# First expert layer: a 32-row fp32 block per expert in column tiles, and a sweep in place of branches

### Which function is being tuned?

```python
x = x + 0.5 * ffn(layernorm(x))          # first expert layer
x = x + attention(layernorm(x))          # 16 heads, 1024 keys per sequence
x = x + 0.5 * ffn(layernorm(x))          # second expert layer, same weights

# ffn: 8 experts, D = 512, H = 352, the best 2 of 8 per token, weights normalised
probs = softmax(h @ router_w.T); vals, idx = top_k(probs, 2)
for gup, dp, cw in experts:
    gate, up = split(h @ gup.T)          # each 352 wide
    acc += cw * (silu(gate) * up @ dp.T)
```

### What does the change do?

The first layer loses its nested branches. Each expert has three unconditional blocks, in the order third (rows 256 to 287, the "short" block of 32 rows), first, second. The short block uses the weights as they were loaded, in fp32, without splits: gate and up in three column tiles of 32 (by parts of H), the down projection in four (by parts of D). Its result lies in four partition groups, is moved by four DMAs into a 32 x 512 tile and scattered from there. If any expert's count exceeds 288, a sweep behind one branch at the end of the layer computes the blocks 2 to 7 of all experts, with semaphores of its own; the sweep of the second layer gets semaphores of its own too, and the additions that stood for skipped blocks are gone.

```diff
-            always = 2 if m == 0 else 1
-            plain = [(m, e, k) for e in range(experts) for k in range(always)]
-            chain = [[(m, e, k) for k in range(always, kb)] if m == 0 and j == always - 1 else []
-                     for e in range(experts) for j in range(always)]
+            plain = [(m, e, k) for e in range(experts) for k in ((2, 0, 1) if m == 0 else (0,))]
+            sweep = [(m, e, k) for e in range(experts) for k in range(2 if m == 0 else 1, kb)]
...
+            y_short = pair[0:SHORT, 0, :, :]
+            rowsT_short = pair[:, 1, 0, 0:KC * SHORT].rearrange("p (c t) -> p c t", t=SHORT)
+            actsT_short = pair[:, 1, 1, 0:HT * SHORT].rearrange("p (c t) -> p c t", t=SHORT)
...
-            def level(i, rest, b, before):
...
-                _, e, k = rest[0]
-                with engine.If(held[e] > k * P):
-                    front(rest[0])
-                    finish(b, before, [])
-                    middle(rest[0], b)
-                    level(i, rest[1:], rest[0], b)
-                with engine.Else():
-                    finish(b, before, [])
-                    step(i, b, rest)
...
+            for i in range(len(plain) + 1):
+                before = plain[i - 1] if i else None
+                start(i, before)
+                finish(i, before)
+            with engine.If(most > MOST[m]):
+                engine.wait_ge(y_copied, blocks.n[plain[-1]])
+                for n, b in enumerate(blocks.sweep[m]):
+                    sweep(n, b)
...
+            e, part = divmod(i, 3)
+            if part == 0:
+                return None, (0, range(DN_CHUNKS)) if i == 0 else None
+            gu = (e + 1, (EARLY, LATE)[part - 1])
+            return gu, (e + 1, range(part - 1, part)) if e + 1 < NE else None
...
+            def move_short(b):
+                e, slot = b[1], blocks.slot[b]
+                sp.wait_ge(y_copied, blocks.n[b])
+                if e >= 2:
+                    sp.wait_ge(short_out, 16 * (e - 1))
+                for j in range(SHORT_PARTS):
+                    sp.dma_start(y_short[:, e % 2, j * P:(j + 1) * P], y_sb[j * SHORT:(j + 1) * SHORT, slot, 0:P]).then_inc(short_moved, 16)
...
-                        if i % 2 == 0 and i // 2 + 2 < NE + 2:
-                            load_gu(i // 2 + 2)
-                        if i % 2 and i // 2 + 2 < NE:
-                            load_dn(i // 2 + 2)
+                        e, part = divmod(i, 3)
+                        if part == 1 and e + 2 <= NE or e == NE:
+                            load_gu(min(e + 2, NE + 1))
+                        if part == 2:
+                            if e + 2 < NE:
+                                load_dn(e + 2)
+                            move_short(blocks.plain[0][3 * e])
...
+            def scatter_short(b):
+                m, e, k = b
+                pool.wait_ge(short_moved, 16 * SHORT_PARTS * (e + 1))
+                nc.gpsimd.indirect_dma_start(
+                    out=y_rows, out_offset=bass.IndirectOffsetOnAxis(ap=result_row[0:SHORT, e, k:k + 1], axis=0),
+                    in_=y_short[:, e % 2, :], in_offset=None, bounds_check=CHOSEN * TOK - 1, oob_is_err=False
+                ).then_inc(short_out, 16)
...
+                for c in chunks:
+                    for j in range(HT):
+                        part = slice(j * SHORT, (j + 1) * SHORT)
+                        width = min(P, H - j * P)
+                        to = ps[part, GATE_BANK + blocks.bank[b], 0:2 * P].rearrange("p (g h) -> p g h", h=P)[:, :, 0:width]
+                        mm = pe.matmul(to, rowsT_short[:, c, :], both[:, 2 * c:2 * c + 2, j * P:j * P + width],
+                                       start=c == 0, stop=c == KC - 1, tile_position=(0, j * SHORT))
...
+                    for c in range(HT):
+                        rows_used = min(P, H - c * P)
+                        for j in range(D // P):
+                            mm = pe.matmul(ps[j * SHORT:(j + 1) * SHORT, Y_BANK, 0:P], actsT_short[0:rows_used, c, :],
+                                           dn_raw[0:rows_used, item % 2, c * D + j * P:c * D + (j + 1) * P],
+                                           start=c == 0, stop=c == HT - 1, tile_position=(0, j * SHORT))
```

More of the change, by code:

```diff
@@ L350, in macaron_block @@
         y_out = [sem(f"y_out{n}") for n in range(2)]
-        own_dma = {b: sem("own_dma_%d_%d_%d" % b) for b in blocks.behind_branch}
-        own_y_stored = sem("own_y_stored")
+        short_moved, short_out = sem("short_moved"), sem("short_out")
+        sweeps = [Sweep(lambda name: sem(f"sweep{m}_{name}")) for m in range(len(TILES))]
         pair_in = [sem(f"pair_in{n}") for n in range(2)]
@@ new lines, in wait_rows_in, with run_blocks @@
+        def wait_rows_in(engine, b):
+            engine.wait_ge(rows_in[blocks.rows_slot[b]], 16 * blocks.rows_uses[b])
+        def run_blocks(engine, m, begin, start, finish, sweep, most=None):
+            plain = blocks.plain[m]
+            begin(plain)
+            if most is None:
+                engine.wait_ge(counts_ready, m + 1)
+                most = load_count(engine, NE)
+            for i in range(len(plain) + 1):
[6 more added lines that the diff above has]
+                    sweep(n, b)
@@ L527, in stack_head, with per_expert @@
+        def per_expert(m):
+            return len(blocks.sweep[m]) // NE
         def stack_head(engine, g, h, done, cols=slice(0, TOK)):
@@ L754, in start, with finish, run, sweep @@
                 return run
-            def front(b):
-                if b not in [bs[0] for bs in blocks.chain[0] if bs]:
-                    gather(b)
-            def finish(b, before, left_out):
-                if before and before not in blocks.kept:
-                    scatter(before)
-            def sweep(b):
-                gather(b)
-                scatter(b)
+            def finish(m):
+                def run(i, before):
+                    if before and not blocks.short(before) and before not in blocks.kept:
+                        scatter(before)
+                    if m == 0 and i % 3 == 2:
+                        scatter_short(blocks.plain[0][i - 2])
+                return run
+            def sweep(m):
+                lane = sweeps[m]
+                def run(n, b):
+                    _, e, k = b
+                    pool.wait_ge(lane.marked, 2)
+                    if n:
+                        pool.wait_ge(lane.rows_full, n)
+                    nc.gpsimd.indirect_dma_start(
+                        out=rows[:, 3, :], out_offset=None, in_=h_rows,
+                        in_offset=bass.IndirectOffsetOnAxis(ap=token_row[:, e, k:k + 1], axis=0)).then_inc(lane.rows_in, 16)
+                    pool.wait_ge(lane.y_copied, n + 1)
+                    to = beyond_row[:, e:e + 1] if m == 0 and k == 2 else result_row[:, e, k:k + 1]
+                    nc.gpsimd.indirect_dma_start(
+                        out=y_rows, out_offset=bass.IndirectOffsetOnAxis(ap=to, axis=0), in_=y_sb[:, 2, :], in_offset=None,
+                        bounds_check=CHOSEN * TOK - 1, oob_is_err=False).then_inc(lane.y_out, 16)
+                return run
             def lower(j, all_cols, c, done):
@@ L931, in skip_sweep, with front @@
-            def skip_sweep():
-                b, n = blocks.sweep[1][0], len(blocks.sweep[1])
-                skip(blocks.sweep[1])
-                advance(act, acts_hi, blocks.nb[b] - 1, n)
-                advance(act, y_copied, blocks.nb[b] - 1, n)
-                advance(act, gu_hi_done, GU_SWEEP * GU_CHUNKS, NE * GU_CHUNKS)
-                advance(act, dn_hi_done, DN_SWEEP * DN_CHUNKS, NE * DN_CHUNKS)
+            def front(b):
+                if blocks.short(b):
+                    return
+                act.wait_ge(rows_full, blocks.n[b])
+                if blocks.slot_free[b]:
+                    act.wait_ge(up_full, blocks.n[blocks.slot_free[b]])
+                nc.scalar.activation(rowsT_hi[:, blocks.slot[b], :], ps[:, ROWS_BANK, :], ACT.Copy).then_inc(rows_hi, 1)
@@ new lines, in gate @@
+            def gate(b):
+                bank = blocks.bank[b]
+                if blocks.bank_free[b]:
+                    act.wait_ge(acts_done, blocks.n[blocks.bank_free[b]])
+                if blocks.short(b):
+                    act.wait_ge(up_full, blocks.n[b])
+                    nc.scalar.activation(silu[0:HT * SHORT, bank, 0:P], ps[0:HT * SHORT, GATE_BANK + bank, 0:P],
+                                         ACT.Silu).then_inc(silu_done, 1)
+                else:
+                    act.wait_ge(gate_full, blocks.n_whole[b])
+                    nc.scalar.activation(silu[:, bank, :], ps[:, GATE_BANK + bank, 0:H], ACT.Silu).then_inc(silu_done, 1)
@@ new lines, in back_acts, with back_y @@
+            def back_acts(b):
+                if blocks.short(b):
+                    return
+                act.wait_ge(acts_full, blocks.n[b])
+                if blocks.n[b] > 1:
```

(103 more changed lines are left out.)

558 lines of the change are left out of this document (244 added, 314 removed).

### What did one profiled run look like?

One profiled execution on the slowest core, in us unless ns is written; L12 is line 12 of the kernel. 1 busy time (PEld: TensorE's weight loads), 2 busy tenths in 40 slices (PEclk: granted clock), 3 DMA queues, 4 the chain that ended last, 5 costly groups with the idle time before them and its releaser, 6 DMA issues. The chain is left out here.

```text
span 527.9 us, 7540 instructions; the slowest of 8 cores (511.8 to 527.9 us)
## 1 busy us (share of the span) xinstructions
PE 417.6 (79%) x2618; PEld 334.3 (63%) x2618; DVE 324.5 (61%) x698; ACT 223.6 (42%) x351; POOL 123.9 (23%) x129
## 2 busy tenths in 40 slices
PE   4826497999779999556599999997878785889684
PEld 4516386988669889346488764654444474878572
DVE  4773545645346453359926249486877746899656
ACT  2705243544325543423421634435247224785740
POOL 0003021332213312111410014143343603263300
PEclk9775887999879999968989998999799888899979
DMA  7993644726257104175734601306400512799721
GB/s 210 293 289 88 208 139 158 191 78 176 90 182 245 67 26 142 45 241 155 107 80 121 169 0 45 78 1 173 177 2 18 204 40 39 194 292 314 250 91 46
DMA packets 20385, 72.08 MB, mean 137 GB/s; under 512 B 3870, under 2 KB 5534, under 8 KB 17744
## 3 DMA queue, kind: packets, MB, share of 16 engines
q1 hardware_dynamic: 15968, 58.89, 37.6%
q0 software_dynamic: 4336, 12.19, 8.6%
HBM read 54.69 MB, written 9.96 MB: 122 GB/s over the span
## 5 line engine op out<-in xcount | busy, mean ns | idle before, releaser
L1079 DVE TENSOR_TENSOR gu_lo<-gu_raw,gu_hi 128x704 fp32r<-128x704 f32 (+1 forms) x69 | 65.8, 986 | 17.4 <-ACT gu_hi L832 17.0
L731 POOL DMA_INDIRECT y_rows<-y_sb,result_row x26 | 27.9, 1073 | 130.9 <-ACT y_sb L910 104.7
L721 POOL DMA_INDIRECT rows<-h_rows,token_row x27 | 30.3, 1122 | 110.0 <-DVE result_row L1217 77.5
L832 ACT ACTIVATE gu_hi<-gu_raw 128x704 fp32r<-128x704 f32 (+1 forms) x76 | 53.4, 753 | 3.3 <-DMA gu_raw<-w_gu 3.3
L1278 DVE TENSOR_TENSOR rowsT_lo<-ps,rowsT_hi 128x512 fp32r<-128x512 f32 x28 | 19.3, 689 | 56.1 <-ACT rowsT_hi L885 56.1
L1530 PE MATMUL ps<-dn_hi,actsT_hi 128*128 128x512 f32 x84 | 29.0, 458 | 31.2 <-issue 19.6
L1530 PE MATMUL ps<-gu_hi,rowsT_hi 128*128 128x352 f32 x224 | 52.6, 359 | 0.4 <-issue 0.4
L910 ACT ACTIVATE y_sb<-ps 128x512 f32<-128x512 f32 x28 | 16.7, 597 | 81.8 <-PE ps L1530 65.6
L1043 ACT ACTIVATE pair<-ps 128x1024 f32<-128x1024 f32 x32 | 32.7, 1025 | 36.1 <-PE ps L1815 35.7
L1530 PE MATMUL ps<-gu_lo,rowsT_hi 128*128 128x352 f32 x224 | 47.2, 334 | 0.0
L1405 DVE TENSOR_REDUCE block_max<-ps 128x4 f32<-128x512 f32 x64 | 41.7, 685 | 8.4 <-PE ps L1775 8.1
(11 more groups left out here) (166 smaller groups left out, 812.8 us busy)
## 6 DMA issues: line engine op xcount, KB each, us to landing
gu_raw<-w_gu SPq DMA_DIRECT2D x16, 1408.0 KB
dn_raw<-w_dn SPq DMA_DIRECT2D x16, 768.0 KB
pair<-y_rows SPq DMA_DIRECT2D x10, 512.0 KB, 4.2
gu_raw<-w_attn SPq DMA_DIRECT2D x4, 1024.0 KB
kst<-kT_hi SPq DMA_DIRECT2D x24, 128.0 KB, 2.4
x_sb<-x SPq DMA_DIRECT2D x4, 512.0 KB, 7.6
h_rows<-h_sb SPq DMA_DIRECT2D x6, 256.0 KB, 8.8
kst<-kT_lo SPq DMA_DIRECT2D x12, 128.0 KB, 2.4
```

Source lines behind the costliest of these rows:

```text
L721: nc.gpsimd.indirect_dma_start(out=rows[:, slot, :], out_offset=None, in_=h_rows, in_offset=bass.IndirectOffsetOnAxis(ap=token_row[:, e, k ...
L731: nc.gpsimd.indirect_dma_start(out=y_rows, out_offset=bass.IndirectOffsetOnAxis(ap=result_row[:, e, k:k + 1], axis=0), in_=y_sb[:, slot, : ...
L832: nc.scalar.activation(gu_hi[:, j % 2, cols], gu_raw[place][:, cols], ACT.Copy).then_inc(gu_hi_done, 1)
L1079: v.tensor_tensor(gu_lo[:, j % 2, cols], gu_raw[raw_place(j)[0]][:, cols], gu_hi[:, j % 2, cols].bitcast(F32), ALU.subtract).then_inc(gu_l ...
```

### How fast was the old version?

| what | before |
|---|---|
| time, median of 3 runs | 527.67 us (526.01 to 529.77) |
| span of the profiled execution, slowest core (core 2) | 527.9 us, of 511.8 to 527.9 us |
| TensorE busy | 417.6 us (79%) |
| VectorE busy | 324.5 us (61%) |
| ScalarE busy | 223.6 us (42%) |
| GpSimd busy | 123.9 us (23%) |
| whole blocks run, both layers (rows subtracted at L1278) | 28 on cores 0 to 3, 27 on cores 4 to 7 |
| core 2, 64 to 84 us: TensorE, VectorE, ScalarE busy | 16.81, 9.60, 8.28 us of 20 |
| core 2, 184 to 204 us: the same | 19.12, 10.64, 9.61 us of 20 |

### What did the forecast say?

TensorE was taken to bound the first expert layer; 58 us removed less 28 us for short blocks and 6 us for handoffs and loads gave a 24 us gain, likeliest time 504 us, range 492 to 520 us.

### Did it help?

New time over old: 0.9514, so faster.

The changed kernel takes 501.6 us, median of 5 runs, against 527.67 us before (5 runs measured beside it, 525.76 to 529.77 us). The ratio is 0.9514, 95% interval 0.9475 to 0.9554: 26 us faster. One of the five runs, 532.94 us, fell in a state in which four of the cores are granted a lower clock, and is not part of the ratio.

What follows compares the result with a forecast made beforehand.

Steps and rivals of the forecast that it cites:

- TensorE sets the pace of the first layer, at 6.70 us for a whole block: First expert layer: TensorE runs blocks without a gap, 6.70 us each in steady stretches; VectorE and ScalarE have slack.
- Taken out: 27 us for four third blocks that ran, 20 us of gaps read as the price of branches, 11 us of low clock, 58 us in all: First layer, core 2: four third blocks 27 us, issue gaps 19.6 us, low clock about 11 us leave TensorE's path.
- Put in: eight short blocks at 3.5 us, 28 us, and 6 us for handoffs and loads: First layer: eight short blocks always run, 28 us, plus 6 us for less-hidden gathers, copies and later attention weight loads.
- the 6 us: First layer: allowance for row gathers and engine copies with less time to hide, and attention weights loaded nearer layer end.
- The later parts stay as they are: Behind the first layer: unchanged apart from a jump over the longer sweep; most of the layer's gain reaches the end.
- The slow side: First-layer sweep: an expert over 288 tokens means 48 whole blocks at 6.70 us or more, about 830 us; slower 0.10.

### Why was the prediction right, and which term missed?

The forecast was 504 us, range 492 to 520; measured were 501.6 us. The main cause of the gain: eight branches per core over long unused code had put gaps and low clock into TensorE's stream, worth some 27 us of the first layer on core 2, the slowest, and four third blocks that ran took another 27 us; the change takes both out and puts in eight cheap short blocks for 32 us. These are the steps of the forecast.

**TensorE sets the pace of the first layer, at 6.70 us for a whole block.** The pace holds: after the change TensorE still goes through the steady part of the layer without a gap but for about 1 us per expert. The price holds too. With a whole third block in every expert and no branches the layer ended at 223.3 us, without third blocks at 170.0 us (means of the eight cores): 53.4 us for eight, 6.7 us each. Core 2 alone, the last of the eight in the first of these runs, gives 7.2 us.

**Taken out: 27 us for four third blocks that ran, 20 us of gaps read as the price of branches, 11 us of low clock, 58 us in all.** The main cause of the measured gain is here, and the reading was right. The kernel before, with its third blocks never run, took 516.88 us with the branches kept and 475.21 us when the same condition was one that is decided while the program is built: 41.7 us for eight experts' branches on all engines and the same work. So such branches do cost tens of microseconds, but this is not their price in the kernel before, where four of the eight jumps of core 2 went over one block less. With third blocks never run and the branches decided at build time, the first layer ended at 170.8 us on core 2, in the kernel before at 224.75 us. Those 54 us are what the change takes out there, 4 us less than the sum said: 27 us of third blocks at 6.7 us, and 27 us of branches and what follows them, against 31 us in the forecast. The kernel with eight whole third blocks and no branches gives the same: on the four cores of the first sequence it ends the layer 0.5 us later than the kernel before although it runs four blocks more, which puts the branches at 26 us. How much of that is gap and how much low clock no run separates; the eight gaps of core 2 ahead of down projections in the kernel before are 22.6 us.

The mechanism is the length of the jump. One branch per expert, on TensorE alone and over 480 matmuls that never run, made the changed kernel 31 us slower (537.36 us, 1.0101 of before), or about 4 us per jump, with gaps up to 3.7 us on the slowest core and products at 1.62 us instead of 0.9 us behind one of them. On core 2 the gaps were 21.3 us of the 31.7 us by which the layer ended later; longer products behind them fit the rest. Over 16 matmuls it cost nothing (502.99 us), and the queue that carries instructions had 14 packets fewer (29, against 43 with the long jump and 27 in the changed kernel). The packets stand at the gaps: with the long jump, on the slowest core, one starts 2.6 to 2.8 us ahead of the first product behind each of the eight jumps. In the kernel before, on core 2, one starts 2.6 to 3.0 us ahead of the product behind each of the eight gaps, the longest (7.3 us, from 57.8 us, packet at 62.5 us, product at 65.1 us) as well as the shortest (0.9 us, from 192.1 us, packet at 190.2 us, product at 193.0 us). So the gaps are waits for instructions, and those that the waits view puts down to a weight split are no exception. The Trainium skill, "Runtime: NRT & Kernel Launch", section on instruction fetch mechanics, says that an engine's instruction memory is refilled in 16 KiB blocks of 256 instructions, and that a branch to a target outside the two blocks at hand must wait for the target's block to be fetched. The packets here are of that size (0.70 MB in 43), and the traces agree: 14 packets more and gaps of 1.0 to 3.7 us with the long jump, no time lost with the short one. The Trainium skill, "Advanced Engine Details and Errata", section Control Flow Timing, puts a compare-and-branch at about 108 ns: by that, as an estimate, eight would cost under 1 us, and the run over 16 matmuls agrees.

The length of the gap is another matter: it depends on how late the packet starts after TensorE has run out of work. In the kernel with eight kept branches on all engines the first gap is 8.3 us, as the packet starts only 5.5 us into it, with the DMA engines busy for 0.96 of the gap; the last is 1.3 us, as the packet starts 1.2 us before it. What makes a packet start late is open; no run varied it.

**Put in: eight short blocks at 3.5 us, 28 us, and 6 us for handoffs and loads.** Without any third block the layer ended at 171.1 us on core 2, with short blocks at 202.6 us: 31.5 us, or 3.9 us each, against 34 us forecast (32.2 us, 4.0 us each, over the eight cores). Column tiles overlap as read from the attention part: a group of three of 256 fp32 columns passes in 0.50 to 0.55 us. The Trainium skill, "TensorEngine Tiling (Array Packing)", section Available Configurations, gives four tiles of 128 x 32 without row tiling; this trace agrees, in the attention part four of them pass in 0.45 us. A part of the 6 us is seen, the 8.0 us of waits for actsT_lo in the profile of the changed kernel, where ScalarE does the short block's silu ahead of the copy that TensorE needs next. That row is not a cost of the same size: in the steady part an expert with two whole blocks and no third one took 14.2 us and not the 13.4 us of two paces, and one with the short block 18.7 us.

**The later parts stay as they are.** This is the step that missed, on core 2, which was the slowest before: it wins 6.8 us behind the first layer, 299.3 to 292.5 us. The mean of the eight cores wins 1.6 us there (294.4 to 292.7 us), and core 4, the slowest after, loses 0.7 us. Of the 6.8 us, 2.2 us lie at the very end, from the issue of the second load of result rows to the issue of the output: 13.9 us before, 11.7 us after. On core 2 the three kernels of the old form (before, and third blocks never run with branches folded or kept) take 13.2 to 13.9 us there, and three of the new form (after, with whole third blocks, with none) 11.6 to 11.8 us; the two with a kept branch on TensorE alone take 10.7 and 10.9 us. In the old form TensorE's last products wait for a line of the additions that stand for skipped blocks, so the change in the sweep's bookkeeping is the likely cause, but no run had it alone. TensorE's last products on core 4 in the timeline, first before:

```profile
504.68 5.37 PE L1868 MATMUL ps<-y_sb,h_more 128*128 128x512 f32 x8 [2.79 <-PEq L543]
```

and after:

```profile
494.21 3.67 PE L1931 MATMUL ps<-y_sb,h_more 128*128 128x512 f32 x8 [1.34 <-ACT y_sb L907]
```

L543 is the addition. The idle time ahead of them and their own time fall by 3.2 us together. Core 4 lost 3.5 us elsewhere behind the first layer.

Another 3.7 us lie between the weight load at the start of the second expert layer's blocks and the second load of result rows (57.3 us before, 53.6 us after); core 4 took 53.5 us there before and 53.9 us after. Before, cores 1 to 3 took 56.8 to 57.3 us there and the others 52.5 to 54.8 us; after, all eight took 53.1 to 55.1 us. On core 2 TensorE's waits for actsT_lo in that stretch fell from 5.8 to 2.0 us, and ScalarE waited 6.9 us for weight loads before; why three cores had this is open.

The forecast had 24 us, all in the first layer. On core 2 it was 22.1 us there, from two terms that were both too high (58 against 54 us out, 34 against 31.5 us in), and 6.8 us behind it that the forecast had at nothing: 28.9 us. That the time fell by 26 us only, nearer the forecast, is because another core is now the slowest. So it is in part luck that the total came within 2 us; the sum of the first layer is not luck.

**The slow side.** A count over 288 would have run the sweep, some 830 us. None occurred: the time excludes it.

What the short block itself brings is shown too. With whole third blocks, no branches, the kernel took 525.19 us, 0.9903 of before. So the gain from the branches just pays for running a whole third block in every expert instead of in four; that the third block is 32 rows in column tiles and costs 4.0 instead of 6.7 us in the layer (means of the eight cores) brings the other 4%.

### What carries over to other kernels?

A branch over a long body can cost microseconds on the engine that jumps although the body is never run (1.0 to 3.7 us of gap here over 480 matmuls), and low clock behind that. Ask how many instructions lie between the branch and its target. If the work behind it can be made cheaper than the jump (4.0 us for a short block here), compute it always; keep the rare case behind one branch at the end. A TensorE gap put down to "issue" with a compare-and-branch in front is the sign to look for.

In an experiment with a branch that must not be taken, let only a loaded value decide it. A bound declared for the register decided two conditions here while the program was built, and the branch was gone.

### What did the runs show of the hardware?

- A jump over 480 matmuls that never run: about 4 us per jump in time, instruction packets from 29 to 43 for eight jumps against the same over 16 matmuls, which changed nothing in time (502.99 beside 501.6 us).
- From the start of an instruction packet to the first product behind a long jump: 2.6 to 2.8 us at eight jumps over 480 matmuls, 2.6 to 3.2 us at eight jumps over an expert's six unused blocks (slowest cores). The gaps go from 1.0 to 3.7 us and from 1.3 to 8.3 us.
- A gap can come at full clock and the fall behind it: 0.92, 1.26, 1.48 us for three equal groups of products behind a gap of 3.71 us, but 0.92, 0.84, 0.85 us behind one of 3.28 us in the same run. In the kernel with eight kept branches on all engines the granted clock was 0.84 from 44 to 210 us on core 2, against 0.95 from 44 to 170 us in the same kernel with the branches decided at build time.
- A group of four fp32 column tiles of 256 columns took no longer than one of three: three took 0.50 to 0.55 us, four in the attention part 0.45 us.
